# Layer-0 values folded with the query weights by columns, for both batches at once, ahead of the first unit

## The edit

The function `fold`, which multiplied 77 columns of v0T (stationary) with 512 columns of the query weights for one batch, is gone. In its place the weights are stationary and both batches' 154 columns of v0T move, which gives u transposed, uT. ScalarE copies uT to SBUF (into the space of k0T), and TensorE transposes it to rows for each batch, into two PSUM banks. Rounding, remainders, copies and stacking for both batches now stand ahead of the first unit; those of batch 1 leave unit 2. ScalarE's two DMA issues of stacked probabilities now stand ahead of its rounding of u, and TensorE waits for both remainders of u before the last three quarters of the k1T projection.

```diff
--- before.py
+++ after.py
@@ -79,6 +79,7 @@
             v0T = sb("v0T", [P, CH, BATCH * KEYS], F32, prep)
             v0o = sb("v0o", [KEYS, BATCH, DIM], F32, prep)
             k0T = sb("k0T", [P, CH, BATCH * KEYS], F32, prep)
+            uT = k0T
             raw0 = sb("raw0", [P, CH, DIM], F32, prep)
             bq0_wide = sb("bq0_wide", [P, CH, P], F32, prep)
             bo_sb = sb("bo_sb", [P, DIM], F32, prep)
@@ -144,6 +145,7 @@
         ps_ab = ps_mid[:, 2:4]
         bank = [ps_q] + ps_s + [ps_mid[:, 2], ps_mid[:, 3], ps_out]
         last_out = bank[1:5]
+        rows_of_u = [bank[7], bank[2]]
 
 
         ld_ctx, ld_cols, ld_rows = sem("ld_ctx"), sem("ld_cols"), sem("ld_rows")
@@ -154,11 +156,12 @@
         ld_x = [sem(f"ld_x{t}") for t in range(TILES)]
         ld_last = [sem(f"ld_last{t}") for t in range(TILES)]
         u_copied, v0_copied = sem("u_copied"), sem("v0_copied")
-        u_stacked, v0_stacked, p0_stacked = [sem("u_stacked0"), sem("u_stacked1")], sem("v0_stacked"), sem("p0_stacked")
+        u_stacked, v0_stacked, p0_stacked = sem("u_stacked"), sem("v0_stacked"), sem("p0_stacked")
         v1_spread, pad_zero, half_done = sem("v1_spread"), sem("pad_zero"), sem("half_done")
         stored = [sem(f"stored{t}") for t in range(TILES)]
 
         mm_k0T, mm_a0, mm_c0, mm_v0T = sem("mm_k0T"), sem("mm_a0"), sem("mm_c0"), sem("mm_v0T")
+        mm_uT, uT_ready = sem("mm_uT"), sem("uT_ready")
         mm_v0, mm_u, mm_k1T, mm_v1T, mm_v1 = sem("mm_v0"), sem("mm_u"), sem("mm_k1T"), sem("mm_v1T"), sem("mm_v1")
 
         k0T_ready, v0T_ready, k1T_ready, v1T_ready = sem("k0T_ready"), sem("v0T_ready"), sem("k1T_ready"), sem("v1T_ready")
@@ -345,7 +348,7 @@
                 move(p0_a[KEYS:AROWS, b % 2], p0_a[0:TAIL, b % 2], p0_stacked)
                 move(p0_b[KEYS:BROWS, b % 2], p0_a[TAIL:KEYS, b % 2], p0_stacked)
 
-            stack_weights(u_a, u_b, slice(0, 1), u_stacked[0], u_ready, 1)
+            stack_weights(u_a, u_b, slice(0, BATCH), u_stacked, u_ready, BATCH)
             sp.wait_ge(p0_stacked, 32)
             next_x(0, 0, 0, 2)
             next_x(0, 0, 2, CH)
@@ -373,7 +376,6 @@
                 if k == 2:
                     next_x(i, b + 1, 0, 2)
                     stack_probs(i, b + 1)
-                    stack_weights(u_a, u_b, slice(1, 2), u_stacked[1], u_ready, 2)
                 if k == CH:
                     sp.wait_ge(mm_u, BATCH)
                     sp.wait_ge(wq_ready, 2)
@@ -600,18 +602,26 @@
 
             def round_u(b):
                 act.wait_ge(mm_u, b + 1)
-                nc.scalar.activation(u_a[0:KEYS, b], ps_out[0:KEYS, :], ACT.Copy).then_inc(u_h_ready, 1)
+                nc.scalar.activation(u_a[0:KEYS, b], rows_of_u[b][0:KEYS, :], ACT.Copy).then_inc(u_h_ready, 1)
+
+            def uT_leave(n):
+                act.wait_ge(mm_uT, n + 1)
+                src = bank[3 + n][:, 0:2 * BATCH * KEYS].rearrange("p (e k) -> p e k", e=2)
+                nc.scalar.activation(uT[:, 2 * n:2 * n + 2], src, ACT.Copy).then_inc(uT_ready, 1)
 
             round_wq(0, 2)
             leave(bank[3:5], mm_v0T, v0T, cols_sb[:, 2], v0T_ready, first=0, last=2)
             exp0(0, 0)
             leave(bank[3:5], mm_v0T, v0T, cols_sb[:, 2], v0T_ready, first=2, last=CH)
             round_wq(2, CH)
-            round_u(0)
+            uT_leave(0)
+            uT_leave(1)
             round_p0(0, 0)
             act.wait_ge(p0h_ready, 1)
             act.dma_start(f32(p0_a[KEYS:AROWS, 0]), f32(p0_a[0:TAIL, 0])).then_inc(p0_stacked, 16)
             act.dma_start(f32(p0_b[KEYS:BROWS, 0]), f32(p0_a[TAIL:KEYS, 0])).then_inc(p0_stacked, 16)
+            round_u(0)
+            round_u(1)
             act.wait_ge(bk1_ready, 1)
             leave(bank[1:3], mm_k1T, k1T, bk1_scaled, k1T_ready, scale=SCALE)
             round_q(0, 0)
@@ -654,8 +664,6 @@
                     exps(0, k, h)
                     if k == 2 and h == 2:
                         round_p0(0, 1)
-                if k == 2:
-                    round_u(1)
                 if k == 0:
                     for v in range(BATCH):
                         act.wait_ge(mm_v1, v + 1)
@@ -795,9 +803,7 @@
 
             def u_rest(b):
                 dve.wait_ge(u_h_ready, b + 1)
-                if b == 1:
-                    dve.wait_ge(v0_stacked, 32)
-                nc.vector.tensor_tensor(rest[:, b], ps_out[0:KEYS, :], f32(u_a[0:KEYS, b]), ALU.subtract).then_inc(u_ready, 1)
+                nc.vector.tensor_tensor(rest[:, b], rows_of_u[b][0:KEYS, :], f32(u_a[0:KEYS, b]), ALU.subtract).then_inc(u_ready, 1)
 
             def u_again(b):
                 nc.vector.tensor_copy(u_b[0:KEYS, b], f32(u_a[0:KEYS, b])).then_inc(u_copied, 1)
@@ -813,9 +819,11 @@
             wq_rest(0)
             layer0_probs(0, 0)
             wq_rest(1)
+            p0_rest(0, 0)
             u_rest(0)
-            p0_rest(0, 0)
+            u_rest(1)
             u_again(0)
+            u_again(1)
             dve.wait_ge(ld_bo, 16)
             v0_leave(0)
             v0_leave(1)
@@ -825,7 +833,7 @@
                 nc.vector.tensor_copy(v0_b[0:KEYS, v], v0o[:, v]).then_inc(v0_copied, 1)
             for v in range(BATCH):
                 dve.wait_ge(v0_h_ready, v + 1)
-                dve.wait_ge(u_stacked[0], 32)
+                dve.wait_ge(u_stacked, 32)
                 nc.vector.tensor_tensor(rest[:, v], v0o[:, v], f32(v0_a[0:KEYS, v]), ALU.subtract).then_inc(v0_ready, 1)
 
             def largest(i, k, h):
@@ -936,8 +944,6 @@
                     transposes(0, k - 1, 1)
                     p0_rest(0, 1)
                     inverse_sums(0, k, 3)
-                    u_rest(1)
-                    u_again(1)
                 if k == 3:
                     ct_rest(0, k - 2)
                     transposes(0, k - 1, 0)
@@ -1140,9 +1146,6 @@
                 own = slice(g * P, (g + 1) * P)
                 if first == 0:
                     wait(pe, q_ready, units(i, k))
-                if k == CH and first <= 3 * CH < last:
-                    pe.wait_ge(u_stacked[1], 32)
-                    pe.wait_ge(u_copied, 2)
                 for m in range(first, last):
                     if m < 2 * CH:
                         c = m // 2
@@ -1308,29 +1311,25 @@
             project(bank[3:5], raw3, ctxT_sb, mm_v0T, [ld_w0v, ld_w0v])
             pe.wait_ge(c0_ready, 1)
 
-            def fold(b, first, last):
-
-                for c in range(first, last):
-                    mm = nc.tensor.matmul(ps_out[0:KEYS, :], v0T[:, c, b * KEYS:(b + 1) * KEYS], raw2[:, c],
-                                          start=(c == 0), stop=(c == CH - 1))
-                if last == CH:
-                    mm.then_inc(mm_u, 1)
-
             project(bank[1:3], raw0, ctxT_sb, mm_k1T, [ld_w1k, ld_w1k], 0, 1)
             pe.wait_ge(ld_w1q, 16)
             pe.wait_ge(v0T_ready, CH)
-            fold(0, 0, CH)
+            project(bank[3:5], raw2, v0T, mm_uT, [ld_w1q, ld_w1q])
             pe.wait_ge(ident_ready, 1)
             transpose0(0, 0)
             pe.wait_ge(wq_ready, 2)
             query(0, 0, 0, 4)
+            pe.wait_ge(uT_ready, 2)
+            for v in range(BATCH):
+                to_rows(rows_of_u[v], uT, v, mm_u)
             pe.wait_ge(wq_l_ready, 2)
             query(0, 0, 4, 3 * CH)
             for v in range(BATCH):
                 to_rows(bank[3 + v], v0T, v, mm_v0)
+            pe.wait_ge(u_ready, BATCH)
             project(bank[1:3], raw0, ctxT_sb, mm_k1T, [ld_w1k, ld_w1k], 1, CH)
-            pe.wait_ge(u_stacked[0], 32)
-            pe.wait_ge(u_copied, 1)
+            pe.wait_ge(u_stacked, 32)
+            pe.wait_ge(u_copied, BATCH)
             query(0, 0, 3 * CH, QUERY)
             pe.wait_ge(u_ready, 1)
             project(bank[5:7], raw1, ctxT_sb, mm_v1T, [ld_w1v, ld_w1v], 0, 1)
@@ -1352,8 +1351,6 @@
                     query(0, k + 1, 0, QUERY)
                     layer0(0, 1, 2, TILES)
                 if k == 2:
-                    pe.wait_ge(add0_done, 2)
-                    fold(1, 0, CH)
                     query(0, k + 1, 0, 4)
                     transpose0(0, 1)
                     query(0, k + 1, 4, 10)
```

## The computation

```python
# layer 0
q = x @ Wq.T + bq; k = y @ Wk.T + bk; v = y @ Wv.T + bv
attn = softmax(where(mask == 0, -1e9, q @ k.T))
x1 = attn @ v + x
# layer 1, 16 heads of 32
Q = x1 @ W1q.T + b1q; K = y @ W1k.T + b1k; V = y @ W1v.T + b1v
out = layernorm(softmax(Q @ K.T / sqrt(32)) @ V @ W1o.T + b1o + x1) * gamma + beta
```

## Where the time went without the edit

| | |
|---|---|
| Time, median of 2 runs | 376.7 us (375.04 and 378.36) |
| Profiled execution, own time | 374.56 us |
| Its span | 372.8 us |
| PE busy | 356.7 us (96%) |
| DVE, ACT, POOL busy | 259.3, 253.3, 225.9 us |
| Granted TensorE clock, mean | 0.997 |
| Chain that ended last | PE 85%, ACT 4%, DVE 4%, DMA 2%, issue 2%, SPq 2% |
| DMA moved | 38.82 MB, mean 104 GB/s |

### Profiler output for the unedited kernel

How to read it: one execution, slowest core, us unless ns; L and a number is a source line. 1 busy time by engine, 2 the same in 40 slices (tenths; PEclk the granted TensorE clock), 3 DMA queues, 4 the chain that set the end, 5 groups by cost and what they waited for, 6 DMA issues and landing times.

```text
span 372.8 us, 17167 instructions
## 1 busy us (share of the span) xinstructions
PE 356.7 (96%) x7288; PEld 276.1 (74%) x7288; DVE 259.3 (70%) x591; ACT 253.3 (68%) x1190; POOL 225.9 (61%) x248
## 2 busy tenths in 40 slices
PE   7999999799999999999999999999999999999974
PEld 6969875577777777777777777777777777777653
DVE  0255558467687768776878877876977696757786
ACT  1343798767768776877686976787687768767520
POOL 0430376533553888388855887398838883786483
PEclk9999999999999999999999999999999999999998
DMA  8954742600122141303150323232130203062023
GB/s 286 391 195 121 261 92 82 200 5 4 60 76 78 64 139 58 122 32 105 72 176 4 116 88 118 64 114 89 62 120 30 89 31 105 8 195 86 30 79 121
DMA packets 19111, 38.82 MB, mean 104 GB/s; under 512 B 2238, under 2 KB 3774, under 8 KB 18907
## 3 DMA queue, kind: packets, MB, share of 16 engines
q1 hardware_dynamic: 18495, 37.03, 29.8%
q10 hardware_dynamic: 540, 0.69, 0.6%
HBM read 26.49 MB, written 8.39 MB: 94 GB/s over the span
## 4 chain that ended last, share of the span: by engine, by line
PE 85%; ACT 4%; DVE 4%; DMA 2%; issue 2%; SPq 2%; POOL 0%; ACTq 0%; DVEq 0%
PE ps_qo L1162 26%; PE ps_qo L1251 24%; PE ps_mid L1190 12%; PE ps_mid L1178 5%; PE ps_qo L1114 4%; ACT prob L625 3%; PE ps_hi L1178 3%; PE ps_mid L1077 2%; DMA raw<-in_w0k 2%; PE ps_hi L1269 1%; SPq L360 1%; PE ps_hi L1077 1%; DVE pt L848 1%; PE ps_mid L1269 1%; PE ps_mid L1090 1%
## 5 line engine op out<-in xcount | busy, mean ns | idle before, releaser
L462 POOL TENSOR_TENSOR prob<-prob,rc 128x308 f32<-128x308 f32 x128 | 92.7, 725 | 100.1 <-DVE rc L855 98.1
L625 ACT ACTIVATE prob<-ps_mid,mx 128x77 f32<-128x77 f32 x256 | 79.2, 335 | 46.8 <-DVE mx L836 46.7
L625 ACT ACTIVATE prob<-ps_hi,mx 128x77 f32<-128x77 f32 x256 | 80.1, 379 | 0.0
L848 DVE STREAM_TRANSPOSE pt<-prob 128x768 f32<-128x768 f32 x64 | 61.8, 967 | 7.1 <-PE ps_mid L1190 5.7
L625 ACT ACTIVATION_READ_ACCUMULATOR prob<-ps_hi,mx 128x1 f32 x256 | 66.6, 260 | 0.0
L625 ACT ACTIVATION_READ_ACCUMULATOR prob<-ps_mid,mx 128x1 f32 x256 | 54.9, 214 | 0.0
L1162 PE MATMUL ps_qo<-x_h,wq_h 128*128 128x512 f32 x128 | 53.4, 417 | 0.0
L1190 PE MATMUL ps_mid<-pt,v 32*32 32x128 f32 (+1 forms) x2976 | 48.3, 278 | 3.5 <-DVE pt L848 2.0
L1162 PE MATMUL ps_qo<-x_h,wq_l 128*128 128x512 f32 x128 | 51.2, 400 | 0.0
L836 DVE TENSOR_REDUCE mx<-ps_mid 128x4 f32<-128x308 f32 x64 | 27.6, 472 | 33.2 <-PE ps_hi L1178 33.2
L437 POOL TENSOR_TENSOR x_l<-x_raw,x_h 128x512 fp32r<-128x512 f32 x32 | 41.0, 1306 | 15.1 <-ACT x_h L567 12.7
(11 more groups left out here) (133 smaller groups left out, 677.3 us busy)
## 6 DMA issues: line engine op xcount, KB each, us to landing
x_raw<-in_xT SPq DMA_DIRECT2D x14, 512.0 KB, 3.7
y<-in_x SPq DMA_DIRECT2D x28, 256.0 KB, 3.7
out<-y SPq DMA_DIRECT2D x28, 256.0 KB, 2.1
mask_sb<-in_mask SPq DMA_DIRECT2D x8, 154.0 KB, 3.7
raw<-in_w0q SPq DMA_DIRECT2D x4, 256.0 KB, 7.0
x_raw<-in_xT SPq DMA_DIRECT2D x1, 1024.0 KB, 9.3
raw<-in_w0v SPq DMA_DIRECT2D x1, 1024.0 KB, 10.8
raw<-in_w1q SPq DMA_DIRECT2D x1, 1024.0 KB, 12.9
```

The costliest lines, as they stand in the source:

```text
L462: nc.gpsimd.tensor_tensor(ap, ap, wide(rc[:, k % 2, h], KEYS), ALU.mult).then_inc(prob_done, 1)
L625: e = nc.scalar.activation(prob[:, k % 2, t, h, 0:KEYS], ps_s[h][:, t * KEYS:(t + 1) * KEYS], ACT.Exp, bias=mx[:, k % 2, h, t:t + 1], accu ...
L848: nc.vector.transpose(pt[:, own].rearrange("p h n t r -> p t (h n) r"), prob[:, k % 2, :, own].rearrange("p t h (n r) -> p t (h n) r", r=Q ...
```

## Timing with the edit

The edit cost 0.96% of the run time.

The changed kernel is slower: median 380.5 us over 23 runs (377.0 to 382.26) against 377.56 us over 22 runs of the kernel before, 1.0096 times the time before, with a 95% interval of 1.0066 to 1.0125. That is 3.6 us, with an interval of 2.5 to 4.7.

What follows compares the result with a forecast made beforehand. The prediction took TensorE to bound most of the span and the preparation, but not unit 2. From about 376 us, +2.5 us in the preparation and -0.2 us in unit 2 gave 378.2 us, range 375.2 to 380.8.

Steps and rivals of the forecast that it cites:

- Added TensorE work: Preparation: a projection of about 4.4 us and transposes of 1.04 us replace a 3.59 us fold, about 1.9 us more.
- The wait for the stacked remainder: Preparation: remainders ready near 34.2 us, stacked u landing shortly after 37.4, matmul with u_a near 37.6, 2.5 us later.
- Unit 2: Unit 2: removing the 3.66 us batch-1 fold mostly lengthens TensorE's wait; earlier transposes of the probabilities gain 0.2 us.
- The start of the sum: Whole kernel: the time before taken as about 376 us, from two times 3.3 us apart and a lower profiled one.
- The sum by rows: Whole kernel: 2.5 us lost in the preparation less 0.2 us gained in unit 2, giving +2.3 us.

## Review

### Why the forecast had the direction and missed the size

**Main cause of the slowdown: the preparation became longer, and its delay reaches the end, in full as far as the intervals tell.** In the preparation the changed kernel projects both batches of u and transposes them, where the kernel before folded one batch. The first matmul that needs the stacked u came 14.00 us after the work on u began, against 10.59 before, 3.4 us later, and the whole kernel took 3.6 us more (ratio 1.0096, 1.0066 to 1.0125). With ScalarE's rounding of u moved ahead of two DMA issues and half of the projection's matmuls taken away, that distance was 10.40 us, and the kernel took 0.9990 times the time before (0.9953 to 1.0028). The slowdown was gone, while the mean granted clock stayed where the change had put it (0.983 and 0.982, against 0.988 before), so the clock did not bring the time back. That kernel also has 16 matmul records fewer, and what the number of instructions alone does was not tested.

**Added TensorE work: right.** The forecast had 1.9 us more TensorE work ahead of the first scores: a projection of 4.4 us and eight transposes of 1.04 us for a fold of 3.59 us. The projection took 4.36 us. With the changed kernel's ScalarE rounding u ahead of its two DMA issues, and nothing else altered, TensorE waited no more, and the delay was 12.55 - 10.59 = 1.96 us.

**The wait for the stacked remainder: seen, and mis-sized.** This is the first of two steps that failed. The forecast had TensorE reach the matmul with u_a about 0.2 us ahead of the stacked remainder and gave the whole wait 0.6 us beyond the added work. It measured 1.45 us (14.00 - 12.55). TensorE waited 0.17 us for VectorE's remainder and then 1.05 us for the DMA; the other 0.2 us are not located. The remainder was even ready sooner than forecast, 9.5 us after the work on u began against 9.7. What was too short is the step from there to the matmul with u_a, 3.4 us in the forecast (34.2 to 37.6) and 4.5 us in the trace (33.5 to 38.0). The DMA carries both batches now: the `u_b` one has 128 KB and landed 3.4 us after its issue, where 64 KB had landed in 2.5 us before. Two loads of x (`x_raw`) were also issued at 35.2 us, before it had landed, which the kernel before did not do; no run tells their part from that of the bytes. ScalarE's two DMA issues stood ahead of its rounding of u and held it until 31.55 us, though its input was ready by 30.2 us: the forecast had named this. Moved behind it, they made the remainder leave 1.4 us sooner.

**Unit 2: right that the fold was off the path, wrong that its removal gives a little.** This is the second step that failed: the forecast took 0.2 us off for the fold's removal and had no term for the clock. With the fold cut to a trifle in the kernel before, and nothing else changed, the kernel took 1.0033 times the time before (0.9997 to 1.0069): no gain, where 3.66 us saved in full would have shown as 0.990. TensorE waits in unit 2 for what ScalarE and VectorE make (the layer-0 probabilities, then the exponentials and `p_b`), and the fold had filled that wait. Without it TensorE idles for 3.70 us, the granted clock falls to 1.2 GHz, and the transposes and query matmuls behind it run at half speed. In the profiled execution unit 3 began 1.3 us later still, and by unit 5 the delay was back at 2.9 us. Both kernels have a wait of 2.0 us in unit 3, and the kernel before has a gap of 0.93 us near 75 us besides. Over all runs the mean clock was 0.982 against 0.988, worth an estimated 1.2 us at the 2 us that a run loses with each 0.01. All five profiled executions without a full fold in unit 2 have a stretch at the lower clock there, and the three with one have none. What in unit 2 makes it fall is open: with the fold cut short in the kernel before, it fell while TensorE was busy (0.62 of full speed on average from 57 to 58 us), 1.6 us ahead of the wait. The Trainium skill states the rule in "TensorE: Matmul & The Clock Gate", Part 1: the half rate is the state at rest, and activity is what lifts it. This case's traces agree in that much: 0.59 of full speed from 60 to 65 us without the fold, 1.00 with it, before the change and when the fold was put back.

**The start of the sum.** The forecast took 376 us as the time before, below the measured median, and so its 2.3 us of loss became a forecast only 1.5 us above it. More runs gave 377.56 us. The sum by rows of 2.3 us lay just under the measured interval of 2.5 to 4.7 us; a wait that was 0.9 us too small, a gain of 0.2 us that didn't come and a missing clock term of an estimated 1.2 us would make it 4.6 us, at the upper end of that interval.

**What stays open.** Putting the fold's four matmuls back into unit 2 of the changed kernel, their result unread, kept the clock up and made the stretch from unit 2 to unit 3 0.9 us shorter, yet the kernel took 382.1 us (1.013 times the time before, 1.0089 to 1.0172). With four matmuls of 8 columns in their place it took 382.7 us (1.0141, 1.0067 to 1.0214), so the fold's time need not be the reason. In both kernels TensorE's weight loads have a gap of 1.5 us at the same instruction near 158 us, which no semaphore ended. A late load of TensorE's program would explain it. The Trainium skill says in "Runtime: NRT & Kernel Launch", Instruction fetch mechanics, that the program streams in blocks and that crossing from one to the next is mostly hidden; gaps of this kind would be the part that isn't, but no run here isolated one. Part of the loss may also lie at the start: in two profiled executions with the full unread fold the work on u began 1.8 us later than in the changed kernel, and in that with the 8 columns 0.1 us later. It is also open how much of the changed kernel's own loss is of that kind: its profiled execution has one such gap of 1.0 us at 117 us, and that of the kernel with u rounded ahead of the DMA issues, which has as many instructions, has none there.

### What to carry to other kernels

Work on TensorE is free only where it fills a wait. Moving it from a unit that ScalarE and VectorE bound to a serial preparation turns free time into time paid in full, and the emptied spot may lose the clock as well. For what then has to be ready sooner, follow the whole chain of hand-overs, here transpose, rounding, remainder, DMA issue and landing, and look for what an in-order engine does first: two DMA issues ahead of the rounding made the matmul that needs it 1.45 us later. And a filler that does well in its own unit can still lose in later ones; judge it by whole runs.

### What the hardware showed beyond that

- Runs of one kernel differ by their granted clock, and the time goes with it: runs of the kernel before with a mean clock of 0.997 to 0.998 took 373.5 to 376.5 us, those at 0.979 to 0.980 took 377.9 to 380.2 us.
- The clock can fall ahead of an idle stretch: in the kernel before with the fold of unit 2 cut to one matmul of 8 columns, it was at 0.62 of full speed on average from 57 to 58 us and at 0.50 from 58 us, with TensorE busy until 58.8 us. The wait that followed was 1.82 us long.
- Profiled executions of kernels with the same loads reached the first matmul that makes u between 23.89 and 25.80 us, a spread of 1.9 us ahead of any of the work that the change moved.
- Four matmuls with an unread result, added where TensorE idles anyway, very likely cost time: with ScalarE's early rounding in both, the kernel took 1.0116 times the time before with them and 1.0045 without. Four of 8 columns gave 1.0141, too widely spread (1.0067 to 1.0214) to be told from the 1.0096 of the changed kernel.
